# One-hots 8 steps wide, a gather ring of a whole batch, absolute value by bit operations on VectorE, and an unrolled projection loop in a two-layer graph attention kernel

## The chip, the cores and the metric

The kernel runs on one core of one Trainium2 chip. The metric is the device time of one execution in microseconds. Before the change the median of three runs is 7909.92 us (7897.73 to 7918.28). The program is written per engine: TensorE (PE), VectorE (DVE), ScalarE (ACT), GpSimd (POOL) and SyncE (SP) each have their own ordered list of instructions, and every dependence between two engines is a semaphore that one raises and the other waits for.

## The reference, cut to what matters

12,500 nodes with 128 features, 200,000 edges sorted by destination, 200 relation types. Two attention layers (inputs of the first: the layer-normed, rectified `x`), then a mean over neighbours and a last projection.

```
for l in range(2):
    xj = x[src];  xi = x[dst];  rf = rel_emb[edge_type]
    h = leaky_relu(concat([xj, rf, xi]) @ A1_w[l] + A1_b[l], 0.2)
    e = h @ A2_w[l] + A2_b[l]
    alpha = segment_softmax(e, dst, n)
    gate = sigmoid(edge_conf * G_w[l] + G_b[l])
    msg = (alpha * gate)[:, None] * ((xj @ Wv_w[l] + Wv_b[l]) * rf)
    x = relu(segment_sum(msg, dst) + x @ W0_w[l] + W0_b[l])
```

After it: residual, layer norm, `relu((h + mean of h[src] over dst) @ W + b)`, residual.

## The kernel before, in words

**Edges in steps.** `plan_steps` (L157) cuts the sorted edges into 1664 steps of 128 edges; each step belongs to one block of 128 destination nodes (98 blocks). Steps are handled in batches of 16 (`BATCH`), and a batch in four groups of 4 steps (`GROUP`, `GPB`): 104 batches and 416 groups in each layer, 832 groups in both.

**Tables of a layer.** `relation_tables` (L529) makes the small tables of the 200 relations. `node_tables` (L613) projects each of the 98 node blocks with four 128x128 matrices at once: transpose on PE, copy to SBUF on ACT, one 128x512 float32 matmul, bias on DVE. Fields 0 and 1 of a node go to `source_tab` in DRAM (256 float32, 1 KB a row), field 3 to `own_tab`, and field 2 is split into three bf16 parts that stay in SBUF as `node_q`. Before the change this is a loop over pairs of blocks; ACT also copies each block of `acc` to `x_now` for the transpose, and DVE does all four steps of the split (L720, L724, L729, L733). The output `out` has four blocks of buffer; SP stores each block with two DMAs.

**Attention, one group.** `attention` (L801) runs a pipeline over groups.

- POOL gathers the `source_tab` rows of the sources, one indirect DMA of 128 rows for each step (L927), into `got`, which holds 8 steps (two groups). The gathers of a group wait for `msg_ready` of the group two before it, which had the same slots.
- SP loads `row_sb`, the relation and destination number of each edge of 4 steps, broadcast to all partitions (L899). DVE compares it with partition numbers and gets four one-hot matrices per step, in four instructions of 4 steps each (`one_hots`, L1069), one group ahead of PE.
- PE adds up `z_ps` of 4 steps: five 256-column bf16 matmuls with the relation tables (L964), three 128-column ones with `node_q` (L968), and at the end, for each step, a float32 matmul of the identity with the gathered row (L974), which waits for the gather. `z_ps` has two buffers; PE starts a group when `msg_ready` says that the group two before is out of the buffer.
- ACT takes the absolute value of `z` into `bent` (L1049) and then, step by step, copies 0.6 z with a running sum into `straight_sum` (L1052). DVE multiplies `bent` by plus or minus 0.4 (`bend`, L1108), and ACT sums it into `bent_sum` (`sum_bent`, L1024) at the start of its next group. DVE multiplies the gathered value by the relation part of `z` into `msg` (`weigh`, L1118) and raises `msg_ready`.
- Two batches later ACT scales `msg` by the softmax weight (`scale_group`, L1015), PE sums it by destination with a selector matrix (`add_up`, L948; the selector is L1081 on DVE), and DVE adds the sums to `acc` (`add_step`, L1101).
- The softmax of a batch (maxima, carries between steps) runs in small DVE, ACT and PE instructions between the groups; PE turns small tiles with matmuls by the identity (L988, L993, L1000).

The order in each engine is written out by hand in `emit`: DVE in a group does the selector, then four times (`add_step` of the group before, one `one_hots`), then `bend`, then `weigh`. PE does `z`, then `add_up`, then one small softmax matmul. ACT does `sum_bent` of the group before, `scale_group`, then reads `z`.

**The rest.** `combine`, `layer_norm`, `neighbour_sums` (a second gather loop, L1261) and `finish` are not changed.

## Time and profile before

| what | value |
|---|---|
| median of 3 runs | 7909.92 us (7897.73 to 7918.28) |
| profiled execution: first to last instruction | 7930.5 us |
| PE, DVE, ACT, POOL busy share of it | 76%, 68%, 47%, 62% |
| mean granted TensorE clock | 0.837 |

The time of the profiled execution is given by its span alone, 7930.5 us. The page of the profile divides it in 40 slices of 198 us. Attention of the first layer fills slices 3 to 14, the second slices 16 to 28; in them PE is busy over 90% of nearly every slice and its clock is granted in full. From slice 29 on PE has half its clock and gathers run alone: that is `neighbour_sums`. A row that names an idle time and a releaser (`<-`) says for how long the engine stood still ahead of these instructions and whose event let it go on. A matmul of float32 operands is recorded as two instructions.

### The profile page before, as it was taken

The page shows a single profiled execution, that of the slowest core. Times are in us where ns is not written, and L with a number is a line of the kernel's source. Part 1 is how long each engine was busy: PE and PEld are TensorE (multiplying, and loading weights), DVE is VectorE, ACT ScalarE, POOL GpSimd, SP SyncE. Part 2 cuts the span into 40 slices and gives each one's busy share as a digit, 9 for nine tenths or more (in the row PEclk, how much of TensorE's full clock was granted, in tenths as well). Part 3 has the DMA queues.
Part 4 walks back from the last instruction along what each step waited for, and adds up shares of the span by engine and source line. Part 5 has one row for each costly group of instructions (what it writes and reads, how often), then busy time and mean ns, then how long its engine had stood idle before and what let it go on. Part 6 is the DMA issues. An engine that isn't in the chain of part 4 may idle for free. (4 is left out here: it accounts for less than half of the span.)

```text
span 7930.5 us, 194551 instructions
## 1 busy us (share of the span) xinstructions
PE 6038.0 (76%) x46725; PEld 5005.7 (63%) x46725; DVE 5353.8 (68%) x15840; ACT 3711.5 (47%) x19399; POOL 4926.4 (62%) x5032
## 2 busy tenths in 40 slices
PE   1589999999999958999999999996155555555554
PEld 0278888888888835888888888885133333333332
DVE  3878888888888877888888888887533333333334
ACT  0367777777777744777777777775000000000002
POOL 0066667666666614766666666663277777777771
PEclk9999999999999979999999999997555555555556
DMA  5344454445445434455445444454322222222223
GB/s 122 104 129 140 138 140 138 137 139 140 137 140 140 135 106 139 137 140 141 137 139 139 141 138 138 139 138 122 101 53 53 53 53 53 53 53 53 53 53 107
DMA packets 709911, 894.58 MB, mean 113 GB/s; under 512 B 326064, under 2 KB 455000, under 8 KB 709848
## 3 DMA queue, kind: packets, MB, share of 16 engines
q0 software_dynamic: 214032, 548.99, 25.0%
q1 hardware_dynamic: 495815, 344.88, 16.0%
q8 instruction: 24, 0.39, 0.0%
q14 instruction: 40, 0.32, 0.0%
HBM read 824.24 MB, written 68.91 MB: 113 GB/s over the span
## 5 line engine op out<-in xcount | busy, mean ns | idle before, releaser
L927 POOL DMA_INDIRECT a_got<-source_tab,a_index x3328 | 3323.6, 999 | 1514.0 <-issue 1002.2
L964 PE MATMUL a_z_ps<-rel_tabs,a_hot 128*128 128x256 bf16 x16640 | 2387.2, 275 | 55.6 <-DVE a_hot L1069 39.9
L1331 PE MATMUL s_sum_ps<-s_got,s_sel 128*128 128x129 f32 x3328 | 1148.2, 478 | 1125.4 <-DVE s_sel L1347 910.7
L1313 POOL DMA_INDIRECT s_got<-h_tab,s_index x1664 | 1584.4, 952 | 509.9 <-issue 434.4
L1331 PEld LDWEIGHTS s_sum_ps<-s_got,s_sel 128*128 128x128 f32 x3328 | 800.9, 318 | 1472.6 <-DVE acc L1357 705.3
L964 PEld LDWEIGHTS a_z_ps<-rel_tabs,a_hot 128*128 128x128 bf16 x16640 | 1466.6, 98 | 253.4 <-issue 64.1
L1357 DVE TENSOR_TENSOR acc<-acc,s_sum_ps 128x129 f32 x1664 | 481.9, 290 | 1332.3 <-PE s_sum_ps L1331 1215.6
L1069 DVE TENSOR_SCALAR a_hot<-a_row_sb,iota_part 128x512 bf16<-128x512 bf16 x3336 | 1234.6, 371 | 183.1 <-DMA a_row_sb<-row_tab 182.5
L974 PE MATMUL a_z_ps<-a_got,ident 128*128 128x128 f32 x6656 | 1079.0, 292 | 256.0 <-DMA a_got<-source_tab,a_index 249.0
L1015 ACT ACTIVATE a_msg<-a_msg,a_wgt 128x128 f32<-128x128 f32 x3328 | 1064.4, 403 | 155.6 <-DVE a_wgt L1139 155.6
L1101 DVE SCALAR_TENSOR_TENSOR acc<-acc,a_shrink,a_sum_ps 128x129 f32 x3328 | 1109.9, 334 | 9.3 <-DVE acc L1101 2.4
L968 PE MATMUL a_z_ps<-node_q,a_hot 128*128 x9984 | 1106.7, 220 | 0.0
L974 PEld LDWEIGHTS a_z_ps<-a_got,ident 128*128 128x128 f32 x6656 | 861.1, 191 | 358.6 <-DMA a_got<-source_tab,a_index 346.1
L1049 ACT ACTIVATE a_bent<-a_z_ps 128x512 f32<-128x512 f32 x832 | 497.0, 597 | 1226.7 <-PE a_z_ps L974 1172.0
L1423 ACT ACTIVATE f_x_now<-acc 128x128 f32<-128x128 f32 x1 | 0.3, 309 | 2183.6 <-DVE acc L1448 2183.6
L948 PE MATMUL a_sum_ps<-a_msg,a_sel 128*128 128x129 f32 x6656 | 983.2, 288 | 31.1 <-DVE acc L1101 18.1
L1024 ACT ACTIVATE a_bent<-a_bent 128x128 f32<-128x128 f32 x3328 | 999.2, 329 | 0.0
L968 PEld LDWEIGHTS a_z_ps<-node_q,a_hot 128*128 128x128 bf16 x9984 | 842.2, 98 | 79.0
L948 PEld LDWEIGHTS a_sum_ps<-a_msg,a_sel 128*128 128x128 f32 x6656 | 844.8, 194 | 61.6 <-DVE acc L1101 19.2
L1052 ACT ACTIVATE a_unread<-a_z_ps 128x128 bf16<-128x128 f32 x3328 | 870.6, 284 | 0.0
L1108 DVE TENSOR_TENSOR a_bent<-a_bent,a_sign 128x512 f32<-128x512 f32 x832 | 576.9, 693 | 404.1 <-ACT a_bent L1049 391.9
L1024 ACT ACTIVATION_READ_ACCUMULATOR a_bent<-a_bent 128x1 f32 x3328 | 734.4, 221 | 0.0
(194 smaller groups left out, 5218.7 us busy)
## 6 DMA issues: line engine op xcount, KB each, us to landing
a_row_sb<-row_tab SPq DMA_DIRECT2D x834, 256.0 KB
a_got<-source_tab,a_index POOLq DMA_INDIRECT x3328
s_got<-h_tab,s_index POOLq DMA_INDIRECT x1664, 2.5
source_tab<-n_out SPq DMA_DIRECT2D x196, 128.0 KB, 1.7
own_tab<-n_out SPq DMA_DIRECT2D x196, 64.0 KB, 1.5
m_own<-own_tab SPq DMA_DIRECT2D x28, 448.0 KB, 3.7
a_gate<-gate_tab SPq DMA_DIRECT2D x416, 8.0 KB
skip_tab<-l_other SPq DMA_DIRECT2D x1, 6272.0 KB
```

What stands on the lines that cost most here:

```text
L927: pool.indirect_dma_start(got[:, g % 2, j, :, :].rearrange("p f d -> p (f d)"), None, C.source_tab, bass.IndirectOffsetOnAxis(ap=index[:, ...
L948: mm = pe.matmul(sum_ps[j // 2][:, j % 2, 0:AW], sel[:, g % 2, j, :], msg[:, par, g * GROUP + j, :], start=True, stop=True)
L964: pe.matmul(z_ps[g % 2][:, j, :], hot[:, g % 2, pack, j, :], C.rel_tabs[:, n, :, :].rearrange("p f d -> p (f d)"), start=(n == 0 and j % 2 ...
L968: pe.matmul(z_ps[g % 2][:, j, 0:D], hot[:, g % 2, 3, j, :], node_q[:, bass.ds(place[j] + s * D, D)], start=False, stop=False, skip_group_c ...
L974: last_mm = pe.matmul(z_ps[g % 2][:, j, 0:D], C.ident[:, :], got[:, g % 2, j, 0, :], start=False, stop=True, skip_group_check=True)
L1015: act.activation(msg[:, par, n, 0:D], msg[:, par, n, 0:D], ACT.Copy, scale=wgt[:, par, 0, n:n + 1])
L1024: total = act.activation(bent[:, j, :], bent[:, j, :], ACT.Copy, accum_out=bent_sum[:, at, n:n + 1])
L1052: total = act.activation(unread[:, g % 2, j, :], z_ps[g % 2][:, j, 0:D], ACT.Copy, scale=0.6, accum_out=straight_sum[:, par, n:n + 1])
L1069: hots = dve.tensor_scalar(hot[:, g % 2, pack, :, :], keys, C.iota_part[:, pack % 3:pack % 3 + 1], None, ALU.is_equal)
L1101: dve.scalar_tensor_tensor(out=a, in0=a, scalar=shrink[:, par, n:n + 1], in1=sum_ps[j // 2][:, j % 2, 0:AW], op0=ALU.mult, op1=ALU.add).th ...
L1313: pool.indirect_dma_start(got[:, g, j, 0:D], None, C.h_tab, bass.IndirectOffsetOnAxis(ap=index[:, par, n:n + 1], axis=0)).then_inc(got_in[ ...
L1331: mm = pe.matmul(sum_ps[j // 2][:, j % 2, 0:AW], sel[:, g % 2, j, :], got[:, g, j, :], start=True, stop=True)
```

## The change

- The absolute value leaves ACT. `bend` on DVE now reads `z_ps` itself as int32, clears the sign bit and flips it by the sign of the weight (`a2_sign` holds that bit); it waits for `straight_summed` of its group, and for `bent_summed` of the group before. `sum_bent` multiplies by 0.4. `bent` has two buffers. `weigh` no longer waits for `straight_summed`; PE does, ahead of a group.
- One-hots are made 8 steps wide: `row_sb` and `hot` hold two halves of 8 steps; a DMA brings 8 steps, and `one_hots` runs two instructions in each group instead of four.
- `got` holds 16 steps. The gathers of a group wait for `msg_ready` of the group four before.
- A gathered row stays 256 float32 in one piece; only the indexing changes. `ident_h` is made at the start and read by nothing.
- The small matmuls by the identity at L988, L993 and L1000 become `pe.transpose`.
- `node_tables` is unrolled: no `x_now` (PE transposes `acc` directly), four `out_ps` buffers, the two casts of the split on ACT, one pair of DMAs for two blocks, `out` with two buffers of two blocks.

```diff
+ROW = 2 * D
+HALF = 2 * GROUP
+RING = GPB * GROUP
...
-        row_sb = K.sb("row_sb", [P, 2, GROUP, 2, P], BF16)
-        got = K.sb("got", [P, 2, GROUP, 2, D])
-        hot = K.sb("hot", [P, 2, 4, GROUP, P], BF16)
-        bent = K.sb("bent", [P, GROUP, D])
+        row_sb = K.sb("row_sb", [P, 2, HALF, 2, P], BF16)
+        got = K.sb("got", [P, RING, ROW])
+        hot = K.sb("hot", [P, 2, 4, HALF, P], BF16)
+        bent = K.sb("bent", [P, 2, GROUP, D])
...
-                    for g in range(GPB):
-                        waits(sp, hot_ready, k * GPB + (g - 1))
...
+                    for h in range(2):
+                        waits(sp, hot_ready, k * 2 + (h - 1))
...
                 for g in range(GPB):
-                    wait_alone(pool, msg_ready, k * GPB + (g - 1), passed)
+                    wait_alone(pool, msg_ready, k * GPB + (g + 1 - GPB), passed)
...
-                        pe.wait_ge(hot_ready, grp + 1)
+                        if g % 2 == 0:
+                            pe.wait_ge(hot_ready, k * 2 + (g // 2 + 1))
                         waits(pe, msg_ready, grp - 1)
+                        waits(pe, straight_summed, grp - 1)
...
-                        pe.matmul(small_ps[:, 2, :], prob[:, :], C.ident[0:BATCH, 0:BATCH], start=True, stop=True)
+                        pe.transpose(small_ps[:, 2, :], prob[:, :], C.ident[0:BATCH, 0:BATCH])
...
-                        waits(act, bent_summed, k * GPB + g)
-                        act.activation(bent[:, :, :], z_ps[g % 2][:, :, 0:D], ACT.Abs).then_inc(bare_ready, 1)
...
-                    dve.wait_ge(bare_ready, k * GPB + (g + 1))
-                    dve.tensor_tensor(bent[:, :, :], bent[:, :, :],
-                                      C.a2_sign[:, :].unsqueeze(1).to_broadcast([P, GROUP, D]), ALU.mult
-                                      ).then_inc(bent_ready, 1)
+                    dve.wait_ge(straight_summed, k * GPB + (g + 1))
+                    waits(dve, bent_summed, k * GPB + (g - 1))
+                    dve.scalar_tensor_tensor(out=bent[:, g % 2, :, :].bitcast(I32),
+                                             in0=z_ps[g % 2][:, :, 0:D].bitcast(I32), scalar=0x7FFFFFFF,
+                                             in1=C.a2_sign[:, :].unsqueeze(1).to_broadcast([P, GROUP, D]),
+                                             op0=ALU.bitwise_and, op1=ALU.bitwise_xor).then_inc(bent_ready, 1)
...
+                def hots(g, j):
+
+                    if j % 2 == 0:
+                        one_hots(k0 + 2 * (par & (g // 2)), (par + g // 2) % 2, 1 - g // 2, g % 2 * 2 + j // 2)
```

The new projection loop, without the parts of PE that only carry waits:

```diff
+            for i in range(pairs):
+                two = slice(2 * i, 2 * i + 2)
+                sp.wait_ge(biased, 2 * i + 2)
+                sp.dma_start(sources[:, two, :], out[:, i % 2, :, 0:2, :].rearrange("p n f d -> p n (f d)")
+                             ).then_inc(stored[i % 2], 16)
+                sp.dma_start(own[:, two, :], out[:, i % 2, :, 3, :]).then_inc(stored[i % 2], 16)
...
+                act.activation(C.node_q[:, 2 * i:2 * i + 2, 0, :], out[:, i % 2, :, 2, :], ACT.Copy
+                               ).then_inc(dst_cast, 1)
...
+                act.activation(C.node_q[:, 2 * i:2 * i + 2, 1, :], dst_rest[:, :, :], ACT.Copy).then_inc(dst_cast, 1)
...
+            for i in range(pairs):
+                add_bias(i, 0)
+                if i >= 1:
+                    subtract_high(i - 1)
+                add_bias(i, 1)
+                if i >= 1:
+                    subtract_middle(i - 1)
```

## Rows read from the trace of the kernel before

**Rows 1.** Windows: busy us and instructions of each engine, granted clock, DMA share, GB/s

```profile
600.00:2700.00 2100.00, 1988.06 (x18567) 1767.04 (x18565) 1753.90 (x5370) 1524.72 (x8192) 1451.12 (x1456) 1.00 0.50 139
300.00:350.00 50.00, 45.02 (x126) 18.18 (x125) 49.25 (x125) 21.85 (x82) 0.00 (x0) 1.00 0.51 163
```

**Rows 2.** Waits: engine and line, whom it waited for, us in total, times, longest

```profile
POOL a_got L927 <- DVE a_msg L1118: 508.1, 445, 11.9
PEld a_z_ps L974 <- DMA a_got<-source_tab,a_index: 346.1, 476, 2.5
PE a_z_ps L974 <- DMA a_got<-source_tab,a_index: 249.0, 346, 2.3
DVE a_hot L1069 <- DMA a_row_sb<-row_tab: 182.5, 179, 2.0
ACT a_msg L1015 <- DVE a_wgt L1139: 155.6, 208, 3.6
```

**Rows 3.** PE in order of time in one batch: start us, length us

```profile
1514.96 1.10 PE L974 MATMUL a_z_ps<-a_got,ident 128*128 128x128 f32 x6
1516.81 0.49 PE L974 MATMUL a_z_ps<-a_got,ident 128*128 128x128 f32 x2 [0.74 <-DMA a_got<-source_tab,a_index]
...
1518.31 0.72 PE L964 MATMUL a_z_ps<-rel_tabs,a_hot 128*128 128x256 bf16 x5
...
1521.18 1.16 PE L974 MATMUL a_z_ps<-a_got,ident 128*128 128x128 f32 x8
1522.17 0.34 PE L948 MATMUL a_sum_ps<-a_msg,a_sel 128*128 128x129 f32 x1
```

**Rows 4.** Groups by line: xcount, busy us, mean ns of one, idle us before them

```profile
L927 POOL DMA_INDIRECT a_got<-source_tab,a_index x3328 | 3323.6, 999 | 1514.0 <-issue 1002.2 <-DVE a_msg L1118 508.1 <-DMA a_blk_q<-block_tab 3.7
L1069 DVE TENSOR_SCALAR a_hot<-a_row_sb,iota_part 128x512 bf16<-128x512 bf16 x3336 | 1234.6, 371 | 183.1 <-DMA a_row_sb<-row_tab 182.5
L974 PE MATMUL a_z_ps<-a_got,ident 128*128 128x128 f32 x6656 | 1079.0, 292 | 256.0 <-DMA a_got<-source_tab,a_index 249.0
L1101 DVE SCALAR_TENSOR_TENSOR acc<-acc,a_shrink,a_sum_ps 128x129 f32 x3328 | 1109.9, 334 | 9.3 <-DVE acc L1101 2.4 <-PE a_sum_ps L948 1.5
L1108 DVE TENSOR_TENSOR a_bent<-a_bent,a_sign 128x512 f32<-128x512 f32 x832 | 576.9, 693 | 404.1 <-ACT a_bent L1049 391.9 <-issue 0.8
L1357 DVE TENSOR_TENSOR acc<-acc,s_sum_ps 128x129 f32 x1664 | 481.9, 290 | 1332.3 <-PE s_sum_ps L1331 1215.6 <-DVE acc L1357 12.9 <-issue 1.7
L1000 PE MATMUL a_small_ps<-ident,a_prob 16*128 16x16 f32 x416 | 82.7, 272 | 0.0
L720 DVE CAST node_q<-n_out 128x256 f32 x96 | 28.2, 294 | 0.0
L729 DVE CAST node_q<-n_rest 128x256 f32 x96 | 27.1, 283 | 0.0
```

**Rows 5.** POOL in order of time: start us, length us, idle before

```profile
1511.56 1.43 POOL L927 DMA_INDIRECT a_got<-source_tab,a_index  x1 [0.30 <-issue]
1513.30 1.54 POOL L927 DMA_INDIRECT a_got<-source_tab,a_index  x1 [0.30 <-issue]
1515.14 0.95 POOL L927 DMA_INDIRECT a_got<-source_tab,a_index  x1 [0.30 <-issue]
```

**Rows 6.** DVE in order of time at the same moment

```profile
1511.48 0.69 DVE L1108 TENSOR_TENSOR a_bent<-a_bent,a_sign 128x512 f32<-128x512 f32 x1
...
1513.35 0.66 DVE L1081 TENSOR_TENSOR a_sel<-iota_free,a_dstc 128x512 f32<-128x512 f32 x1
```

**Rows 7.** ACT in order of time in the group that starts at 1517.34

```profile
1517.34 0.60 ACT L1049 ACTIVATE a_bent<-a_z_ps 128x512 f32<-128x512 f32 x1 [2.44 <-PE a_z_ps L974]
1517.83 0.27 ACT L1052 ACTIVATE a_unread<-a_z_ps 128x128 bf16<-128x128 f32 x1
...
1518.83 0.33 ACT L1024 ACTIVATE a_bent<-a_bent 128x128 f32<-128x128 f32 x1
...
1520.00 0.41 ACT L1015 ACTIVATE a_msg<-a_msg,a_wgt 128x128 f32<-128x128 f32 x1
```

**Rows 8.** DMA issues: xcount, KB each, us to landing

```profile
source_tab<-n_out SPq DMA_DIRECT2D x196, 128.0 KB, 1.7
```

More of the change, by code:

```diff
@@ L122, in make_constants, with _ @@
         made = K.sem("made")
+        halved = K.sem("halved")
         block = K.block()
+        @block.scalar
+        def _(act):
+            act.wait_ge(made, 4)
+            act.activation(C.ident_h[:, :], C.ident[:, :], ACT.Copy).then_inc(halved, 1)
+            act.wait_ge(halved, 1)
         @block.gpsimd
@@ L620, in node_tables @@
         bias = K.sb("bias", [P, 4, D])
-        x_now = K.sb("x_now", [P, 2, D])
         xt = K.sb("xt", [P, 2, P])
-        out = K.sb("out", [P, 4, 4, D])
-        rest = K.sb("rest", [P, 2, D])
+        out = K.sb("out", [P, 2, 2, 4, D])
+        dst_rest = K.sb("dst_rest", [P, 2, D])
         xt_ps = [K.ps(f"xt_ps{i}", [P, P]) for i in range(2)]
-        out_ps = [K.ps(f"out_ps{i}", [P, 4 * D]) for i in range(2)]
+        out_ps = [K.ps(f"out_ps{i}", [P, 4 * D]) for i in range(4)]
         cleared = K.sem("cleared")
         loaded = K.sem("loaded")
-        staged = K.sem("staged")
         turned = K.sem("turned")
@@ L633, in node_tables @@
         biased = K.sem("biased")
-        split_step = K.sem("split_step")
-        stored = [K.sem(f"stored{i}") for i in range(4)]
+        dst_cast = K.sem("dst_cast")
+        dst_left = K.sem("dst_left")
+        dst_done = K.sem("dst_done")
         folded = K.sem("folded")
+        stored = [K.sem(f"stored{i}") for i in range(2)]
         block = K.block()
-        own = C.own_tab.rearrange("(i p) d -> i p d", p=P)
-        sources = C.source_tab.rearrange("(i p) d -> i p d", p=P)
+        own = C.own_tab.rearrange("(i p) d -> p i d", p=P)
+        sources = C.source_tab.rearrange("(i p) d -> p i d", p=P)
+        pairs = BLOCKS // 2
         @block.sync
@@ new lines, in _ @@
+            for n in range(2):
+                sp.wait_ge(stored[n], 32 * ((pairs + 1 - n) // 2))
+        @block.tensor
+        def _(pe):
+            pe.wait_ge(loaded, 96)
+            for i in range(BLOCKS + 1):
+                if i < BLOCKS:
+                    if i >= 2:
+                        pe.wait_ge(copied, i - 1)
+                    pe.transpose(xt_ps[i % 2][:, :], C.acc[:, i, 0:D], C.ident[:, :]).then_inc(turned, 1)
+                if i >= 1:
+                    pe.wait_ge(copied, i)
+                    if i == 1:
+                        pe.wait_ge(folded, 1)
+                    if i >= 5:
+                        pe.wait_ge(biased, i - 4)
+                    pe.matmul(out_ps[(i - 1) % 4][:, :], xt[:, (i - 1) % 2, :],
+                              w[:, :, :].rearrange("p f d -> p (f d)"), start=True, stop=True).then_inc(projected, 1)
@@ new lines, in _, with cast_dst, cast_dst_rest @@
+        @block.scalar
+        def _(act):
+            def cast_dst(i):
+                act.wait_ge(biased, 2 * i + 2)
+                act.activation(C.node_q[:, 2 * i:2 * i + 2, 0, :], out[:, i % 2, :, 2, :], ACT.Copy
+                               ).then_inc(dst_cast, 1)
+            def cast_dst_rest(i):
+                act.wait_ge(dst_left, i + 1)
+                act.activation(C.node_q[:, 2 * i:2 * i + 2, 1, :], dst_rest[:, :, :], ACT.Copy).then_inc(dst_cast, 1)
+            for i in range(BLOCKS):
+                act.wait_ge(turned, i + 1)
+                if i >= 2:
+                    act.wait_ge(projected, i - 1)
+                act.activation(xt[:, i % 2, :], xt_ps[i % 2][:, :], ACT.Copy).then_inc(copied, 1)
+                if i % 2 == 1 and i >= 5:
+                    cast_dst_rest(i // 2 - 2)
+                    cast_dst(i // 2 - 1)
+                elif i == 3:
+                    cast_dst(0)
+            cast_dst_rest(pairs - 2)
+            cast_dst(pairs - 1)
+            cast_dst_rest(pairs - 1)
@@ L844, in attention @@
         rows_in = [K.sem(f"rows_in{i}") for i in range(2)]
[L845 removed]
+        got_in = [K.gather_sem(C.root, f"got_in{i}") for i in range(RING)]
         cleared = K.sem("cleared")
@@ L967, in emit @@
                             for s in range(3):
-                                pe.matmul(z_ps[g % 2][:, j, 0:D], hot[:, g % 2, 3, j, :],
+                                pe.matmul(z_ps[g % 2][:, j, 0:D], hot[:, g // 2, 3, at, :],
                                           node_q[:, bass.ds(place[j] + s * D, D)],
```

173 lines of the change are left out of this document (57 added, 116 removed).

## The prediction

> **What bounds the kernel now.** I read the windows first, then the waits, then the engines in order of time. A steady stretch of the first layer's attention [rows 1] lasts 2100 us and holds 1456 gathers, 16 for a batch: 91 batches of 23.08 us. In it PE is busy for 94.7%, DVE for 83.5%, ACT for 72.6%; POOL is busy for 69.1%, and with the 0.30 us that it spends ahead of each gather [rows 5] for 90%. The clock is granted in full (1.00). So PE sets the pace, and the question is what in its time is work. The waits [rows 2] show one wait of PE that matters: its matmul with the gathered rows (L974) waits for the gather, 249.0 us on the matmul side and 346.1 us on the weight side. Behind it stands POOL, which waits 508.1 us for `msg_ready`: with 8 slots it may start a group's gathers only when the group two before is weighed. The reader sees it in PE in order of time [rows 3]: the L974 block from 1514.96 is cut by 0.74 us, while an undisturbed one goes from 1521.18 to 1522.17.
>
> I size this stall from two sides. The wait rows give 346 us. The other way: the L974 matmuls were busy 1079.0 us [rows 4], 1.30 us for each of 832 groups, where the undisturbed block [rows 3] is recorded as 1.16 and the cut one as 1.59; with 1.11 for a clean block (0.05 off the 1.16, which itself waited a little) the rest is 0.19 x 832 = 155 us, and 249.0 + 155 = 404 us. I take 375 us for both layers, 1.8 us a batch.
>
> **The change, part by part.**
>
> *Gather ring of 16 slots.* POOL may run three groups ahead, some 16 us, where a gather takes 0.95 us and its row lands within the next group. The wait for the gather goes, if POOL's own rate holds: 16 x (0.95 + 0.30) = 20.0 us a batch from the short gathers [rows 5], 16 x (0.999 + 0.301) = 20.8 us from the mean [rows 4] (1002.2 / 3328 = 0.301). PE without its stall needs 23.08 - 1.8 = 21.3. POOL is late only if it slows further: its cover is 0.5 to 1.3 us a batch. I put -375 us, with 346 and 404 as ends; if POOL's mean rate is the floor nothing of this is lost, as 20.8 is under 21.3.
>
> What lengthens a gather is seen by laying POOL beside DVE [rows 5, 6]: the gather of 1.43 us starts 0.08 us after a `bend` (L1108) starts, the one of 1.54 us has the selector (L1081) 0.05 us behind its start, and both of these read two operands from SBUF. The 0.95 one meets neither. The new `bend` reads `z_ps` from PSUM and only one operand from SBUF, so about half of these collisions should go and the mean gather come down.
>
> *8-wide one-hots.* 3336 instructions of 371 ns [rows 4] become about half as many. One of 1024 elements costs DVE between 371 ns (nothing for the width) and 742 ns (nothing gained), so DVE gains 0 to 617 us of busy time. DVE idles 16.5% of the stage [rows 1] and is not the bound: 0 on the path. The row loads on SP become half as many of 512 KB. They go out ahead by a half batch instead of a group. DVE waited for them 182.5 us in 179 waits [rows 2], 1.0 us each, hidden by its idle time. If each of some 416 loads came 1 us late, it would be 416 us on DVE, behind which `add_step`, `bend` and `weigh` stand; its idle time in the two stages, 0.165 x 104 x 2 x 23.08 = 792 us, covers that too. I take 0, ends -50 and +100.
>
> *Absolute value on DVE.* ACT loses an instruction of 0.60 us a group, 0.49 us from start to start (1517.34 to 1517.83) [rows 7]. ACT is not the bound. `bend` becomes a scalar_tensor_tensor of 512 elements from PSUM. No row has it. Below: the tensor_tensor it replaces, 693 ns. Between 129-element forms with a PSUM operand the first form costs 334 against 290 [rows 4], so 693 + 44 = 737, the nearest. Above: two passes, 2 x 693 = 1386. I take 737. But now `bend` starts behind ACT's sums and not beside them. In the group at 1517.34 [rows 7] the sums end at 1518.83; without the first 0.49 they end at 1518.34, `bend` ends near 1519.10, and `sum_bent`, which started at 1518.83, starts 0.27 us later. Behind it on ACT stands `scale_group`, which started at 1520.00; its four copies of at most 0.41 us end by 1521.64, and PE asks for them at 1522.17 [rows 3]: 0.53 us of slack. A shift of 0.27 leaves half of it. So in three groups of four it costs 0. In the first group of a batch `scale_group` waits 0.75 us for the weights anyway (155.6 us in 208 waits) [rows 2], behind `bend`, `weigh` and a wider one-hot on DVE; there I charge the whole shift, 0.25 x 208 = +50 us, ends 0 and +150.
>
> *PE's small matmuls as transposes.* L1000 has 416 records for 208 calls at 82.7 us [rows 4]; a transpose leaves one record of the two. Half of it is 41 us of busy time, and the two others (L988, L993) are smaller; as matmuls overlap, I take -40 for the three, ends 0 and -80. The wait for `straight_summed` ahead of a group was satisfied a group ago: 0, at most +40 for the instruction.
>
> *Projection loop.* In the window of 50 us [rows 1] DVE is busy 49.25 us, PE 45.02. With 6 DVE instructions for a pair of blocks, 125 of them are 20.8 pairs, 2.40 us a pair. DVE loses the casts L720 and L729, 0.294 + 0.283 [rows 4], and would need 1.8 us; PE's busy time is 2.16 us a pair and becomes the bound. ACT takes the casts and drops the copies to `x_now`; it was busy 1.05 us a pair. 98 pairs x 0.24 = -24 us. What is late next, beside PE, is the store: `out` still holds two pairs, a pair now goes in two larger DMAs issued only when both blocks are ready, and landing was 1.7 us for 128 KB [rows 8]; with 384 KB in 2.16 us it may hold the loop near its old pace, so the ends are 0 and -50. I take -25.
>
> *The start of a layer.* 16 gathers go out without a wait instead of 8, and the first batches, which ran with stalls, are shorter: -10 us. The sign table, `ident_h` and the indexing of a row (256 float32 before and after) are under 1 us.
>
> *Sum.* -375 + 50 - 40 - 25 - 10 = -400 us. The profiled execution has 7930.5 us, so its like would have 7530. The median of the runs stands 20.6 us below that span, and I carry the difference over: 7910 - 400 = 7510 us. Batches should come at 21.3 us.
>
> **One rule of the skill, weighed.** The Trainium skill (page "SBUF — State Buffer", section "Who interferes with whom") says that VectorE in its two-port modes, which a 16-bit tensor_scalar can enter, locks GpSimd out of the port pair for a whole instruction, and that one with two SBUF inputs contends with GpSimd's reads. The second half agrees with the gathers of 1.43 and 1.54 us; the first is the fourth rival below, and the gather of 0.95 us at 1515.14, which ran in a stretch of one-hots, does not bear it out.
>
> **Rivals.**
>
> 1. *POOL becomes the bound.* With PE packed, more gathers meet DVE. For it: 20.8 us of the mean rate is close to 21.3. Against it: half of the two-operand instructions go. At 1.39 us a gather a batch is 22.2 us, and (23.08 - 22.2) x 208 = 183 us are gained, with the other -20: about 7710. It decides from 1.33 us a gather on. Chance 0.14.
> 2. *The gain is half given back by the longer chain* (bend behind the sums, then `scale_group`, then `add_up`), some 0.2 us in each group: 832 x 0.2 = 166, 7680. For it: the slack of 0.53 us in one group is not the slack of all. Chance 0.10. That the ring does not act (the next batch's index table comes too late to gather ahead) would leave 7850; `index` has two buffers and is asked for when the batch two before is weighed, which is in time. Chance 0.03.
> 3. *Slower: the bit form takes two passes or more.* Place: `bend`, ahead of `sum_bent`, `scale_group` and `add_up`. At 1.39 us the shift is 0.27 + 0.65 = 0.92, past the slack by 0.39: 832 x 0.39 = 325 us, 7835, still faster. From a `bend` of about 1.5 us on, the gain is gone; at 1.7 us the time is 7510 + 832 x (0.27 + 0.96 - 0.53) = 8090. Against it: no float32 row of DVE shows more than one pass. Chance 0.04.
> 4. *Slower: the wide one-hots hold up the gathers.* If each of the 8 in a batch lengthens a gather as the two-operand forms do, by 0.5 us, POOL needs 20.0 + 4.0 = 24.0 us a batch, 0.9 more than now: 7910 + 190 - 35 = 8065. Chance 0.03.
>
> My own case holds 0.62 (7430 to 7590). That it goes below 7430, since neither the chain nor DVE costs anything and the stall was larger, has 0.04.
>
> **How the numbers follow.** The time is that of the likeliest case, 7510. The range has to hold 8 in 10: my own case and most of rivals 1 and 2, up to 7700; it ends at 7430. Outside are 0.04 below and about 0.14 above. A measurement of this kernel can tell about 0.3% (24 us) from no change. Faster by more: all of my case, rivals 1, 2 and part of 3, 0.90. Same: 0.03. Slower: 0.07.
>
> **What would show it.** The wait of L974 for its gather falls under 50 us; POOL's wait for `msg_ready` falls, and its gathers' mean goes to 0.95 to 0.99 us with POOL busy over 72% of the stage. `bend` near 737 ns. The batch in a window at 21.3 us, PE over 97% busy. In the projection window DVE is no longer at 98%, and a pair takes 2.2 us. I am wrong if L948 or L1015 shows new waits of over 100 us, if a gather takes over 1.03 us in the mean, or if one-hots wait for their rows ahead of `bend` by more than DVE's idle time.

## The result and the profile after

| kernel | median | range | runs | ratio to the kernel before |
|---|---|---|---|---|
| before | 7908.57 us | 7897.73 to 7918.28 | 4 | |
| changed | 7766.15 us | 7760.32 to 7768.41 | 4 | 0.9828 (0.9812 to 0.9844) |

The change gains 142 us. 400 were forecast, and the range ended at 7700. The profiled execution has a span of 7766.6 us, 163.9 less than the one before; sums of rows below are held against this 163.9, as rows and spans come from the same executions.

The windows of the changed kernel; the columns are those of [rows 1], which answer to it:

```profile
600.00:2700.00 2100.00, 1985.67 (x18724) 1764.81 (x18722) 1656.67 (x4756) 1417.31 (x8016) 1479.10 (x1493) 1.00 0.47 143
300.00:350.00 50.00, 47.26 (x133) 19.40 (x133) 43.04 (x89) 27.77 (x89) 0.00 (x0) 1.00 0.54 174
```

A batch takes 2100 / 1493 x 16 = 22.5 us, where 23.08 were and 21.3 were forecast. PE is busy for 94.6% of the stage, as before: its stall has not gone, it has moved. The groups by line say where it went (columns of [rows 4], to which they answer):

```profile
L917 POOL DMA_INDIRECT a_got<-source_tab,a_index x3328 | 3308.6, 994 | 1356.5 <-issue 1034.4 <-DVE a_msg L1111 232.1 <-DMA a_blk_q<-block_tab 89.9
L956 PE MATMUL a_z_ps<-rel_tabs,a_hot 128*128 128x256 bf16 x16640 | 2367.1, 273 | 121.1 <-DVE a_hot L1061 42.2 <-DVE a_msg L1111 30.4 <-issue 29.2
L966 PE MATMUL a_z_ps<-a_got,ident 128*128 128x128 f32 x6656 | 924.2, 282 | 1.2 <-DMA a_got<-source_tab,a_index 1.0 <-DVE acc L1093 0.3
L937 PE MATMUL a_sum_ps<-a_msg,a_sel 128*128 128x129 f32 x6656 | 1040.8, 289 | 196.1 <-DVE acc L1093 177.0 <-ACT a_msg L1009 11.0
L1061 DVE TENSOR_SCALAR a_hot<-a_row_sb,iota_part 128x1024 bf16<-128x1024 bf16 x1672 | 793.2, 475 | 0.9 <-DMA a_row_sb<-row_tab 0.8
L1101 DVE SCALAR_TENSOR_TENSOR a_bent<-a_z_ps,a_sign 128x512 int32<-128x512 int32 x832 | 575.3, 692 | 882.6 <-ACT a_unread L1045 856.7 <-issue 7.1
L992 PE MATMUL a_small_ps<-ident,a_prob 16*128 16x16 f32 x208 | 48.1, 231 | 1.0 <-ACT a_prob L1037 1.0
```

Two groups of the kernel before that no row ahead of the prediction shows, and which it should have shown:

```profile
L948 PE MATMUL a_sum_ps<-a_msg,a_sel 128*128 128x129 f32 x6656 | 983.2, 288 | 31.1 <-DVE acc L1101 18.1 <-ACT a_msg L1017 11.0
L964 PE MATMUL a_z_ps<-rel_tabs,a_hot 128*128 128x256 bf16 x16640 | 2387.2, 275 | 55.6 <-DVE a_hot L1069 39.9 <-issue 11.4
```

Add busy and idle time of each group, since a stall inside a block is recorded partly as busy time. The gather matmul goes from 1079.0 + 256.0 to 924.2 + 1.2: 409.6 us gained. `add_up` (L948, now L937) goes from 983.2 + 31.1 to 1040.8 + 196.1: 222.6 us lost, to a wait for `add_step` on DVE. The first matmuls of z (L964, now L956) lose 45.4. The waits of the changed kernel show the new one on both sides of PE (line, whom it waited for, us in total, times, longest; it answers to [rows 2]):

```profile
ACT a_bent L1016 <- DVE a_bent L1101: 647.2, 831, 0.8
PEld a_sum_ps L937 <- DVE acc L1093: 285.5, 611, 1.0
POOL a_got L917 <- DVE a_msg L1111: 232.1, 138, 2.8
PE a_sum_ps L937 <- DVE acc L1093: 177.0, 422, 2.7
```

What this wait is can be read in the engines in order of time (start us, length us, idle before). PE in one group of the changed kernel:

```profile
1507.68 1.11 PE L966 MATMUL a_z_ps<-a_got,ident 128*128 128x128 f32 x8
1508.62 1.06 PE L937 MATMUL a_sum_ps<-a_msg,a_sel 128*128 128x129 f32 x8
...
1512.58 1.11 PE L966 MATMUL a_z_ps<-a_got,ident 128*128 128x128 f32 x8
1513.52 0.69 PE L937 MATMUL a_sum_ps<-a_msg,a_sel 128*128 128x129 f32 x4
1514.58 0.71 PE L937 MATMUL a_sum_ps<-a_msg,a_sel 128*128 128x129 f32 x4 [0.36 <-DVE acc L1093]
```

and DVE beside it:

```profile
1510.00 0.69 DVE L1101 SCALAR_TENSOR_TENSOR a_bent<-a_z_ps,a_sign 128x512 int32<-128x512 int32 x1 [1.68 <-ACT a_unread L1045]
...
1510.67 0.67 DVE L1111 TENSOR_TENSOR a_msg<-a_got,a_z_ps 128x512 f32<-128x512 f32 x1
1511.27 0.33 DVE L1206 SCALAR_TENSOR_TENSOR a_top<-a_mask,a_carried_c,a_top 16x128 f32<-16x128 f32 x1
1511.53 0.67 DVE L1073 TENSOR_TENSOR a_sel<-iota_free,a_dstc 128x512 f32<-128x512 f32 x1
1512.13 0.33 DVE L1093 SCALAR_TENSOR_TENSOR acc<-acc,a_shrink,a_sum_ps 128x129 f32 x1
1512.39 0.47 DVE L1061 TENSOR_SCALAR a_hot<-a_row_sb,iota_part 128x1024 bf16<-128x1024 bf16 x1
...
1513.79 0.48 DVE L1061 TENSOR_SCALAR a_hot<-a_row_sb,iota_part 128x1024 bf16<-128x1024 bf16 x1
1514.18 0.34 DVE L1093 SCALAR_TENSOR_TENSOR acc<-acc,a_shrink,a_sum_ps 128x129 f32 x1
```

The second pair of `add_up` overwrites the PSUM tile that the last two `add_step` of the group before still read. The last one ends at 1514.52, and PE goes on at 1514.58. What that `add_step` adds had been in PSUM since PE's block of 1508.62. It is late because of DVE's order: it stands behind `bend`, for which DVE stood idle 1.68 us; then come `weigh`, the selector, and two one-hots and a few small softmax instructions between the four `add_step`. I call this the chain: ACT's sums, `bend`, `weigh`, selector, `add_step` with one-hots between, `add_up`.

### The profile page after: what moved, and what is told of

Read it like the earlier page. It is cut to its first block and busy times, and to the rows that moved or that the text cites. A ratio compares the mean times of both kernels' runs of the same rounds, so it can differ in the third digit from the quotient of the medians.

```text
span 7766.6 us, 185795 instructions
## 1 busy us (share of the span) xinstructions
PE 5911.4 (76%) x46099; PEld 4901.4 (63%) x46099; DVE 5005.2 (64%) x13978; ACT 3412.1 (44%) x18567; POOL 4904.1 (63%) x5032
## 5 line engine op out<-in xcount | busy, mean ns | idle before, releaser
L956 PE MATMUL a_z_ps<-rel_tabs,a_hot 128*128 128x256 bf16 x16640 | 2367.1, 273 | 121.1 <-DVE a_hot L1061 42.2
L956 PEld LDWEIGHTS a_z_ps<-rel_tabs,a_hot 128*128 128x128 bf16 x16640 | 1461.1, 98 | 313.0 <-issue 132.9
L1093 DVE SCALAR_TENSOR_TENSOR acc<-acc,a_shrink,a_sum_ps 128x129 f32 x3328 | 1130.2, 340 | 116.4 <-DVE acc L1093 5.1
L937 PE MATMUL a_sum_ps<-a_msg,a_sel 128*128 128x129 f32 x6656 | 1040.8, 289 | 196.1 <-DVE acc L1093 177.0
L1101 DVE SCALAR_TENSOR_TENSOR a_bent<-a_z_ps,a_sign 128x512 int32<-128x512 int32 x832 | 575.3, 692 | 882.6 <-ACT a_unread L1045 856.7
L937 PEld LDWEIGHTS a_sum_ps<-a_msg,a_sel 128*128 128x128 f32 x6656 | 849.7, 193 | 318.3 <-DVE acc L1093 285.5
L966 PE MATMUL a_z_ps<-a_got,ident 128*128 128x128 f32 x6656 | 924.2, 282 | 1.2 <-DMA a_got<-source_tab,a_index 1.0
L966 PEld LDWEIGHTS a_z_ps<-a_got,ident 128*128 128x128 f32 x6656 | 808.9, 192 | 1.7 <-DMA a_got<-source_tab,a_index 1.6
L1061 DVE TENSOR_SCALAR a_hot<-a_row_sb,iota_part 128x1024 bf16<-128x1024 bf16 x1672 | 793.2, 475 | 0.9 <-DMA a_row_sb<-row_tab 0.8
L1045 ACT ACTIVATION_READ_ACCUMULATOR a_unread<-a_z_ps 128x1 f32 x3328 | 688.0, 207 | 0.0
L1016 ACT ACTIVATION_READ_ACCUMULATOR a_bent<-a_bent 128x1 f32 x3328 | 622.0, 187 | 0.0
## 6 DMA issues: line engine op xcount, KB each, us to landing
source_tab<-n_out SPq DMA_DIRECT2D x98, 256.0 KB, 2.2
```

The lines of the kernel that those rows point to most:

```text
L937: mm = pe.matmul(sum_ps[j // 2][:, j % 2, 0:AW], sel[:, g % 2, j, :], msg[:, par, g * GROUP + j, :], start=True, stop=True)
L956: pe.matmul(z_ps[g % 2][:, j, :], hot[:, g // 2, pack, at, :], C.rel_tabs[:, n, :, :].rearrange("p f d -> p (f d)"), start=(n == 0 and j % ...
L966: last_mm = pe.matmul(z_ps[g % 2][:, j, 0:D], C.ident[:, :], got[:, n, 0:D], start=False, stop=True, skip_group_check=True)
L1016: total = act.activation(bent[:, g % 2, j, :], bent[:, g % 2, j, :], ACT.Copy, scale=0.4, accum_out=bent_sum[:, at, n:n + 1])
L1045: total = act.activation(unread[:, g % 2, j, :], z_ps[g % 2][:, j, 0:D], ACT.Copy, scale=0.6, accum_out=straight_sum[:, par, n:n + 1])
L1061: hots = dve.tensor_scalar(hot[:, h, pack, :, :], keys, C.iota_part[:, pack % 3:pack % 3 + 1], None, ALU.is_equal)
```

## The experiments

Times are medians. Each kernel was measured beside the kernel before, whose median there lay between 7899.97 and 7916.59 us, and the ratio is to that one. A batch is 16000 divided by the gathers in the window from 1000 to 2000 us (12000 where a quarter of them is left out).

| kernel | us | ratio to before | batch us | gather ns |
|---|---|---|---|---|
| before | 7908.57 | | 23.1 | 999 |
| changed | 7766.15 | 0.9828 | 22.5 | 994 |
| ring only | 7771.87 | 0.9829 | 22.5 | 1101 |
| bit-form bend only | 7939.35 | 1.0036 | 23.2 | 975 |
| wide one-hots only | 7980.79 | 1.0087 | 23.4 | 1078 |
| ring + bend | 7748.51 | 0.9792 | 22.4 | 1020 |
| ring + bend + wide | 7789.37 | 0.9846 | 22.5 | 993 |
| changed, ring of 8 | 7997.82 | 1.0116 | 23.5 | 993 |
| changed, absolute value on ACT | 7902.57 | 1.0001 | 23.2 | 1144 |

### The parts, one and two at a time

*Ring only*, the kernel before with this edit:

```diff
-        got = K.sb("got", [P, 2, GROUP, 2, D])
+        got = K.sb("got", [P, RING, 2, D])
-                    wait_alone(pool, msg_ready, k * GPB + (g - 1), passed)
+                    wait_alone(pool, msg_ready, k * GPB + (g + 1 - GPB), passed)
```

> The kernel before with the ring of 16 gather slots and nothing else. Theory A (a chain on VectorE, from the sums of ScalarE through bend, weigh, selector and four add_steps to add_up on TensorE, lay under the gather wait all along): the gather wait goes, add_up waits for add_step instead, time 7740 to 7820 us. Theory B (the chain became long because bend now starts behind ScalarE's sums): the old chain is short enough, and the ring alone gives most of the 375 us of gather wait, 7530 to 7620 us.

Measured 7771.87 (before, on the same chip, 7902.8), a gain of 131. The gathers of this kernel, and its window:

```profile
L928 POOL DMA_INDIRECT a_got<-source_tab,a_index x3328 | 3663.1, 1101 | 1021.8 <-issue 896.4 <-DVE a_msg L1118 99.2 <-DMA a_blk_q<-block_tab 26.3
```

```profile
1000.00:2000.00 1000.00, 965.17 (x9054) 859.38 (x9053) 839.20 (x2619) 741.88 (x3996) 783.28 (x712) 1.00 0.50 142
```

With the 0.305 us ahead of each gather (1021.8 / 3328 = 0.307), POOL needs 712 x (1.100 + 0.305) = 1000 us of the 1000: it never pauses. So the ring alone ran into POOL's own pace, with gathers longer by a tenth. The time lies in theory A's range, but not for its reason: PE still waits 121.4 us for gathers, and `add_up` waits only 25.8 us for `add_step`. Theory B's range is missed by 150 us.

*Bit-form bend only* and *ring + bend*. The edit on each:

```diff
-                        act.activation(bent[:, :, :], z_ps[g % 2][:, :, 0:D], ACT.Abs).then_inc(bare_ready, 1)
-                    dve.wait_ge(bare_ready, k * GPB + (g + 1))
-                    dve.tensor_tensor(bent[:, :, :], bent[:, :, :], ...
+                    dve.wait_ge(straight_summed, k * GPB + (g + 1))
+                    dve.scalar_tensor_tensor(out=bent[:, g % 2, :, :].bitcast(I32), ...
```

> The kernel before with the absolute value on VectorE alone. Theory C: gathers are 0.05 to 0.1 us shorter but each still starts only when weigh of two groups before is done, which is a little later now; 7880 to 7940 us. Theory D (the late bend is what costs): 7960 us or more.

> The kernel before with the ring and with the absolute value on VectorE; one-hots stay 4 steps wide. Theory C (two floors lay under the gather wait: POOL's own rate, stretched by VectorE instructions with two SBUF operands, which bend relieves; and the add_step chain, which the wide one-hots lengthen): gathers near 1.03 us instead of 1.10, no wide one-hot between the add_steps, 7650 to 7730 us, under the changed kernel. Theory D (the wide one-hots are innocent, the chain is as it is by the late bend): some 30 us over the changed kernel, 7780 to 7820 us.

Alone the new bend costs 29 us, in theory C's range. On the ring it gains 23 (31 when each is set against its own before), and 7748.51 lies between the ranges of both theories. Both gathers are shorter than with the old bend (975 against 999, 1020 against 1101), and POOL pauses again, but `add_up` now waits in ring + bend:

```profile
L946 PE MATMUL a_sum_ps<-a_msg,a_sel 128*128 128x129 f32 x6656 | 1033.6, 288 | 187.0 <-DVE acc L1100 176.5 <-ACT a_msg L1015 9.9
```

PE waits 3.4 us for gathers here. Ring + bend is already at the changed kernel's wait of 177 us: the limit has gone from POOL over to the chain, at nearly the same height.

*Wide one-hots only* and *ring + bend + wide*, the edit:

```diff
-        hot = K.sb("hot", [P, 2, 4, GROUP, P], BF16)
+        hot = K.sb("hot", [P, 2, 4, HALF, P], BF16)
-                        one_hots(k0, par, 1, j)
+                        hots(0, j)
```

> The kernel before with the 8-wide one-hots alone. Theory C: the last add_step of a group ends later, a part of the groups stall in add_up on top of the gather wait, 7950 to 8030 us. Theory D: within 20 us of the kernel before.

> The kernel before with ring, absolute value on VectorE and 8-wide one-hots, so the changed kernel without the transposes and the unrolled projections. Both theories: 15 us for the projections and 10 to 40 us for the transposes are missing, 7785 to 7830 us. If the transposes cost instead, under 7770 us.

Both times lie in the ranges of theory C and of the second text. The wide form costs 71 us alone and 41 on ring + bend, though it saves DVE 441 us of busy time (1234.6 to 793.2). In the first, `add_up` waits, where it hardly did before, and the gather wait stays:

```profile
L949 PE MATMUL a_sum_ps<-a_msg,a_sel 128*128 128x129 f32 x6656 | 1029.8, 288 | 130.4 <-DVE acc L1103 118.7 <-ACT a_msg L1020 10.6
L977 PE MATMUL a_z_ps<-a_got,ident 128*128 128x128 f32 x6656 | 1053.2, 291 | 194.8 <-DMA a_got<-source_tab,a_index 185.2
```

Part of it shows in the chain: between 600 and 2700 us the last `add_step` of a group ends 3.05 us behind the end of `weigh` in ring + bend, and 3.15 us behind it in ring + bend + wide (means over the groups). At 0.1 us in each of 832 groups that is at most 83 us.

*Changed kernel with the ring of 8*, and *with the absolute value back on ACT* (the edits above, reversed):

> The changed kernel with 8 gather slots and the old wait of the gathers. Both theories: the gather wait of TensorE is back. Theory A: the two waits overlap, and the other parts (projection loop, transposes, start of a layer) are worth some 40 us: 7830 to 7890 us. Theory B: the longer chain adds to the gather wait: 7930 us or more, slower than the kernel before.

> The changed kernel with the absolute value back on ScalarE and bend as the multiplication that starts beside the sums. Theory A: weigh ends about when it did, so the time stays within 30 us of the changed kernel, 7740 to 7800 us. Theory B: the chain is 0.6 us shorter for each of 832 groups, half of which stall, so 7550 to 7650 us.

7997.82 and 7902.57 (before 7902.8). Without the ring both waits are there, 134.8 us of PE for the gather and 170.0 for `add_step`; the two add up, as theory B said and theory A did not, and the ring is worth 232 us here. With the old bend the time is in neither theory's range. Gathers take 1144 ns and POOL is packed again (689 gathers of 1.147 + 0.305 us fill 1000 us): the whole gain is gone. So the bend on PSUM is worth 136 us here, by what it does for POOL: the gather matmul's busy and idle time falls by it from 1018.7 + 144.0 to 924.2 + 1.2 us, while that of `add_up` rises from 1026.2 + 149.4 to 1040.8 + 196.1. What ACT's saved instruction is worth by itself no run shows.

### The order of DVE

*One-hots behind the four `add_step`*, on the changed kernel; the same on the kernel before; and on ring + bend:

```diff
                     for j in range(GROUP):
                         if sums:
                             add_step(k, par, g - 1, j, place)
-                        if logits:
-                            hots(g, j)
+                    if logits:
+                        for j in range(GROUP):
+                            hots(g, j)
                     if logits:
                         bend(g)
```

> The changed kernel with the one-hots of a group moved behind its four add_steps instead of between them, ahead of bend, where VectorE waits for ScalarE. Theory A: the last add_step of a group ends 0.4 to 0.8 us earlier, the wait of add_up falls by as much in the groups that stall, 7600 to 7700 us. Theory B: add_up waits for what starts late, not for what stands between; bend is then pushed back by the one-hots and the time is 7760 us or more.

> The kernel before with its 4-wide one-hots behind the add_steps, nothing else. Theory C: the add_step chain lies under the gather wait, so nothing is gained, within 30 us of the kernel before; if the one-hots push bend back, up to 100 us slower. If the chain were the bound already: 7750 us.

> Ring and absolute value on VectorE on the kernel before, with the 4-wide one-hots behind the add_steps; against the version with 8-wide ones behind, it lacks the width, the transposes and the projections. Theory C: with the one-hots out of the chain width matters little; POOL is the floor, 7600 to 7660 us. If VectorE itself is then full (it spends 1.04 us a group on 4-wide ones, 0.8 on 8-wide), 7680 us or more.

7599.0 (before 7902.8), ratio 0.9611 (0.9595 to 0.9627): 167 us below the changed kernel, with every instruction of it kept, and 1 us under theory A's range. On the kernel before the same order does nothing, 7920.68 against 7916.59: there the chain lies under the gather wait. On ring + bend it gives 7636.37 (before 7916.59), 112 us. That is in theory C's range, but not for its reason: POOL is no floor there, as PE waits 1.2 us in all for gathers.

*The selector in four instructions with one SBUF operand each*, on the reordered kernel, and on ring only:

```diff
-                dve.tensor_tensor(sel[:, g % 2, :, :], C.iota_free[:, :]..., dstc[...]..., ALU.is_equal)
+                for j in range(GROUP):
+                    one = dve.tensor_scalar(sel[:, g % 2, j, :], C.iota_free[:, :], dstc[:, par, n + j:n + j + 1], ...
```

> The changed kernel with the one-hots behind the add_steps, and the selector of a group made by four tensor_scalar instructions of one SBUF operand each instead of one tensor_tensor of two. Theory C (POOL's gathers are stretched by VectorE instructions with two SBUF operands, and POOL is the floor of the version with the one-hots behind): gathers fall from 1.05 us to under 0.98, the time from 7599 to 7450 to 7530 us. Theory E (gathers are stretched by how full the core is, whatever the form): gathers stay at 1.05 us, 7590 us or more.

> The kernel before with the ring and the selector by four tensor_scalar instructions; bend stays a multiplication of two SBUF operands that starts beside ScalarE's sums. Theory C: one of the two kinds of collisions is gone, gathers near 1.03 us instead of 1.10; if the early bend keeps the add_step chain short, 7620 to 7720 us; if the chain is long also with the early bend, 7740 to 7760 us as with ring and late bend. Theory E: gathers stay at 1.10 us, 7770 us.

7630.63 and 7762.25 (before 7916.59): 32 us lost on the first, 10 gained on the second. Gathers go from 1048 to 990 ns and from 1101 to 1081, which is neither theory C's figure nor theory E's, and the selector, inside the chain, keeps DVE busy for 742.2 / 832 = 0.89 us a group in place of 0.67.

### POOL or chain

By then I took 7599 for POOL's pace: its gathers followed one another without a pause there too (739 x (1.049 + 0.305) = 1001 us). The next runs lower POOL's load alone, shorten the chain alone, or take the bytes of the row loads away.

*A quarter of the gathers left out*, on ring only, on the changed kernel, and on the reordered one:

```diff
                     for j in range(GROUP):
+                        if j == 3 and not (isinstance(k, int) and k == 0):
+                            continue
```

> The kernel before with the 16-slot ring; from the second batch of a layer on, every fourth step's gather is left out (its slot keeps old rows), so POOL has 12 gathers a batch instead of 16. Theory (with the ring alone POOL's packed gathers of 1.10 us set the pace, and the chain with the early absolute value lies well below): the time falls from 7772 towards PE's own pace, 7450 to 7600. Rival (the chain over add_step binds with the ring alone too): it stays within 60 us of 7772.

> The changed kernel with every fourth step's gather left out in the same way. Theory (the chain sums, bend, weigh, selector, add_step, add_up sets its pace, not POOL): POOL's idle time grows, the time stays at 7766 within 50 us. Rival (POOL sets it): it falls by over 150 us, as far as the ring alone does.

> The changed kernel with the one-hots behind the four add_steps, and from the second batch of a layer on every fourth step's gather left out (its slot keeps old rows). Theory (7599 is POOL's pace there: its gathers follow one another without a pause, 1.048 + 0.305 us each): 7450 or lower, and waits of add_up for add_step come back. Rival (the chain with the late selector sets 7599, and POOL only keeps step with it): 7570 to 7610, POOL idle.

Ring only falls from 7771.87 to 7645.12, short of the forecast 7450 to 7600: POOL did bind it, and the next limit below is a batch of 21.8 us. PE's wait for gathers is gone there altogether, and the chain has come up in its place, although the bend is the old, early one and the one-hots are narrow:

```profile
L951 PE MATMUL a_sum_ps<-a_msg,a_sel 128*128 128x129 f32 x6656 | 1016.9, 286 | 134.2 <-DVE acc L1104 120.8 <-ACT a_msg L1020 10.3
```

The changed kernel stays, 7765.10: POOL, with 12 gathers, does not bind it at all. Its gathers there:

```profile
L919 POOL DMA_INDIRECT a_got<-source_tab,a_index x2504 | 2486.3, 993 | 2174.8 <-DVE a_msg L1114 1584.1 <-issue 535.2 <-DMA a_blk_q<-block_tab 55.5
```

The reordered kernel stays within 16 us, 7583.24 against 7599.0, and not at 7450: my reading of POOL was a miss. Two rows of the reordered kernel, with all its gathers, would have said so:

```profile
L956 PE MATMUL a_z_ps<-rel_tabs,a_hot 128*128 128x256 bf16 x16640 | 2367.8, 273 | 175.0 <-DVE a_hot L1061 118.4 <-issue 50.2
L966 PE MATMUL a_z_ps<-a_got,ident 128*128 128x128 f32 x6656 | 924.8, 282 | 3.4 <-DMA a_got<-source_tab,a_index 3.3
```

PE waits 3.3 us in all for gathers. What it waits for is DVE: 50.0 us for `add_step` and 118.4 for one-hots (42.2 in the changed kernel), as these now come last. An engine that is always busy is not thereby the bound: POOL starts a layer up to 16 gathers ahead, and at 21.65 us a batch beside 21.62 without its load it hardly loses any of that lead.

*The selector of the next group ahead of `bend`*, on the reordered kernel, and on the changed kernel with nothing else moved:

```diff
+                    if sums and g < GPB - 1:
+                        selectors(k0, par, g + 1)
                     if logits:
                         bend(g)
...
                     if sums:
-                        selectors(k0, par, g)
                         place = fetch_places(dve, blk_acc[:, par, :], g * GROUP - GROUP, BLOCKS * AW)
```

> The changed kernel with the one-hots behind the four add_steps, and in addition the selector of the next group ahead of bend instead of behind weigh, which takes 0.67 us out of the chain. Theory (7599 is POOL's pace, 16 gathers of 1.048 + 0.305 us a batch): 7570 to 7610, the chain's remaining waits of 16 to 34 us go but POOL stays 100% busy. Rival (the chain still binds there): 7500 or lower.

> The changed kernel with the selector of the next group ahead of bend, the one-hots still between the add_steps. Theory (the chain sums, bend, weigh, selector, add_step, add_up sets 7766): 0.67 us leave the chain of each group in which add_up waits, at most 208 x 3 of them: the time falls by 150 to 300 us, to 7470 to 7610, and the wait of add_up for add_step (285.5 and 177.0 us) falls under 150 in sum. Rival (only the one-hots between the add_steps matter): it stays within 50 us of 7766.

The changed kernel alone goes to 7562.37 (before 7906.46), 204 us less. With both moves it is 7379.10 (before 7899.97), ratio 0.9339 (0.9323 to 0.9354): 387 us below the changed kernel, which is a little more than 167 + 204. `add_up` in the first and in the second:

```profile
L937 PE MATMUL a_sum_ps<-a_msg,a_sel 128*128 128x129 f32 x6656 | 978.0, 285 | 76.9 <-DVE acc L1093 49.5 <-ACT a_msg L1009 12.2
```

```profile
L937 PE MATMUL a_sum_ps<-a_msg,a_sel 128*128 128x129 f32 x6656 | 921.7, 281 | 25.7 <-DVE acc L1093 13.7 <-ACT a_msg L1009 11.1 <-DVE a_sel L1073 0.8
```

and the second one's window:

```profile
1000.00:2000.00 1000.00, 995.23 (x9754) 909.73 (x9752) 889.67 (x2477) 735.63 (x4172) 763.53 (x777) 1.00 0.51 156
```

In this window PE is busy for 99.5%, and a batch takes 20.6 us. Why it works is seen in DVE in order of time in that kernel:

```profile
1520.38 1.78 DVE L1093 SCALAR_TENSOR_TENSOR acc<-acc,a_shrink,a_sum_ps 128x129 f32 x4
1522.08 0.88 DVE L1061 TENSOR_SCALAR a_hot<-a_row_sb,iota_part 128x1024 bf16<-128x1024 bf16 x2
1522.87 0.69 DVE L1073 TENSOR_TENSOR a_sel<-iota_free,a_dstc 128x512 f32<-128x512 f32 x1
```

One-hots and selector, which wait for nothing, now fill the time in which DVE stood waiting for ACT's sums (856.7 us at L1101 in the changed kernel, 238.9 here), and the four `add_step` follow `weigh` at once. For both moves I expected 7570 to 7610 and was wrong: I had taken POOL for the bound and its 1048 ns as fixed, and with this order its gathers take 985. For the selector alone the time is in the forecast range, while the two waits of `add_up` (49.5 and 105.1 us) add up to just over the forecast 150. With both moves PE waits 3.5 us in all for gathers, so PE's own work sets the pace; POOL has no pause either (777 x (0.983 + 0.305) = 1001 us), and no run shows how far below its limit would lie.

*Row loads that bring only partition 0*, 4 KB in place of 512, on the reordered kernel:

```diff
-                        sp.dma_start(row_sb[:, h, :, :, :].rearrange(...), over_partitions(...)
+                        top = P if isinstance(k, int) and k == 0 else 1
+                        sp.dma_start(row_sb[0:top, h, :, :, :].rearrange(...), over_partitions(...)[0:top, :]
```

> The changed kernel with the one-hots behind the add_steps; from the second batch on each row load brings only partition 0 (4 KB instead of 512 KB; the one-hots are then of old rows). Theory (the loads of 512 KB stretch the gathers that meet them; the rest of the stretch is DVE's reads): gathers go from 1.048 to 0.99 to 1.02 us and the time from 7599 to 7500 to 7560. Rival (the loads cost POOL nothing): both stay, 1.04 to 1.05 us and 7590 to 7610.

7590.11, and the gathers are no shorter:

```profile
L918 POOL DMA_INDIRECT a_got<-source_tab,a_index x3328 | 3503.6, 1053 | 1021.8 <-issue 1013.3 <-DVE a_msg L1112 4.9 <-DMA a_blk_q<-block_tab 3.6
```

The 512 KB loads do not stretch gathers: the rival holds.

## Why the prediction was wrong, point by point

- **Gather wait, -375 (346 to 404).** The wait went entirely: 409.6 us by its rows, just past the upper end. What was wrong was to enter the stall's whole size as a gain: under it lay two other limits, POOL and the chain, at nearly the same height, and the sum took neither's full length. The ring alone gains 131 us, as POOL binds. With a quarter of the gathers left out it gains 255 of the 375, and PE's wait for gathers is 0; what is missing, 120 us, is matched by `add_up`'s wait for `add_step`, 120.8 us, with the old bend and the old one-hots. So the chain was that long before the change, hidden under the gather wait.
- **The chain, +50 (0 to +150): the step that failed.** I gave the slack as 0.53 us, from `scale_group` on ACT to `add_up`. That link did hold: `add_up` waits 11.0 us in all for ACT, before and after. But `add_up` has a second input, the PSUM tile that `add_step` frees, and I followed `bend` only into ACT and never down DVE's own queue, to what stands behind it. There the bend starts behind ACT's sums, and `add_up` lost 222.6 us, in place of 50. A wait of over 100 us at this line was one of the signs of error that I had named. The runs part the loss in two: the chain of the kernel before (the 120 us above), and what the late bend adds to it, 103 us (7645.12 to 7748.51, ring + bend, where POOL does not bind either). The shift itself was sized well: DVE's idle time ahead of `bend` and `weigh` together goes from 620.5 us in ring only to 811.6 in ring + bend, 0.23 us a group, where I had 0.27. What failed was to take it as hidden behind 0.53 us of slack.
- **Wide one-hots, 0 (-50 to +100).** 475 ns each lies within the bounds of 371 and 742, and waits for rows are gone (182.5 to 0.8 us). But the cost was +71 alone and +41 on ring + bend. I argued from DVE's idle time of 16.5%; most of it stands ahead of `bend` and `weigh` (404.1 and 209.6 us before the change), and the one-hots stood behind both, between the four `add_step`. Moved ahead of `bend` they fill that time: that is the reordered kernel's 167 us.
- **POOL's rate.** The gathers' mean is 994 ns, as forecast (0.95 to 0.99), and a gather with the time ahead of it takes 0.989 + 0.305 = 1.294 us, under the 1.33 from which rival 1 was to decide; a quarter fewer gathers changes nothing. So the cover held in the changed kernel, at its batch of 22.5 us; in a batch of the forecast 21.3 it would have been 0.6 us. Ring only is rival 1 itself: 1.405 us, where it had 1.39, and 22.5 us a batch, where it had 22.2.
- **Bend's duration.** 692 ns, not 737: 832 x 45 ns = 37 us of DVE too much. Two bit operations from PSUM take as long as the one multiplication from SBUF did (693 ns), and rival 3 falls.
- **Transposes, -40.** L1000, L988 and L993 fell from 82.7 + 41.0 + 41.1 to 48.1 + 35.8 + 34.6 us: -46 of busy time. That is not yet a gain, see below.
- **Projection loop, -25.** A pair takes 50 / (89 / 4) = 2.25 us, from 2.40, with 4 DVE instructions for a pair now: 98 x 0.15 = -15. PE is busy for 94.5% there, DVE for 86%. The landing of the two stores rose from 1.7 to 2.2 us.
- **Transposes and loop together, -65.** Ring + bend + wide is the changed kernel without these two, and the step between them is 23 us (7789.37 to 7766.15). Both terms were too large: which of them more, and whether the shorter matmuls merely lengthened PE's waits, no run shows.
- **Start of a layer, -10.** No run shows this term by itself.
- **Rivals.** Rival 2 comes nearest: longer chain, gain half given back. It put the price at 166 us and the loss in `scale_group`; the loss was 223 in `add_up`, by way of DVE's queue, and 45 ahead of z. Rival 4 does not hold at its price: gathers are 993 ns with wide one-hots on ring + bend, and 1020 without. But something of it is there. In the changed kernel, between 600 and 2700 us, 161 gathers take over 1.2 us; 69 of them overlap the selector, and the other 92, one a batch, overlap only one-hots and `add_step`, as this one does, which starts 0.04 us after a wide one-hot. With narrow one-hots no gather of over 1.2 us is of that kind, before the change or in ring + bend.

```profile
1506.46 0.47 DVE L1061 TENSOR_SCALAR a_hot<-a_row_sb,iota_part 128x1024 bf16<-128x1024 bf16 x1
1506.50 1.25 POOL L917 DMA_INDIRECT a_got<-source_tab,a_index  x1 [0.31 <-issue]
```

The rows add up so: -410 + 223 + 45 - 46 - 15 = -203 us, against 164 between the two spans. With the measured 23 us for transposes and loop in place of 46 + 15 the sum is -165. That the remainder closes so well is not proof of each term, as rows of PE overlap. Step by step in whole runs it is 7900 (before), 7645 (ring, POOL relieved), 7749 (ring + bend), 7789 (wide), 7766 (transposes and loop). The wide form alone has longer gathers than the kernel before (1078 ns against 999): between 600 and 2700 us 379 gathers take over 1.2 us, where 178 did before, and in both kernels every one of them overlaps the old bend or the selector. Why more of them meet there is not settled.

A row that I had could have told me. In [rows 4] L1108 shows that DVE already stood idle 391.9 us for ACT ahead of `bend`. Work queued behind such a wait pays for whatever makes `bend` start later, and the new bend does start later. (The idle time of 856.7 us in the changed kernel is not all lateness: wide one-hots alone, with the old bend, raise it to 762.7, as DVE has less to do.)

## What to carry to other kernels

Before you price the removal of a wait, list every input of the engine that waited, and for each the next latest arrival; the smallest of these slacks is what the removal can bring. On an engine that works in order, idle time ahead of an instruction covers only what is queued ahead of it: put work whose inputs are ready ahead of the waiting instruction, and work that others wait for directly behind it. Two moved pieces of DVE's order, with no instruction changed, brought 387 us here, where the whole change had brought 142.

## What the hardware did that I had not expected

- A gather takes 0.94 to 0.95 us undisturbed, but its mean goes with what DVE does: 1101 to 1020 ns when `bend` reads PSUM and one SBUF operand in place of two from SBUF, 1144 to 994 for the same exchange in the changed kernel, and 1048 to 990 when the selector reads one operand. The Trainium skill (page "SBUF — State Buffer", section "Who interferes with whom") says that a DVE instruction with two SBUF inputs contends with a GpSimd instruction that reads SBUF; these runs agree. In ring only, 350 of the 1495 gathers between 600 and 2700 us take over 1.2 us, and each of the 350 overlaps the old bend or the selector. The order counts too: the same instructions with the selector moved give 985 instead of 1048, which no run explains.
- The bytes of the row loads did not matter to POOL: 4 KB in place of 512 KB leaves the gather at 1053 ns against 1048. The same section of the Trainium skill says that DMA does not contend with a compute engine; the run agrees.
- POOL can issue gathers without a pause and still not hold up PE: in the reordered kernel a batch takes 21.65 us with 16 gathers and 21.62 with 12, and PE waits 3.3 us for gathers.
- A one-hot of 1024 bf16 elements takes 475 ns against 371 for 512: doubling the elements adds 104 ns. By these two means, an estimate, some 270 ns of the shorter form do not go with the elements.
